# Transposes moved from the DMA queue to TensorE, the scan taken over -log a, and a second phase in another order

**Profiler page.** The page is one execution under the profiler, slowest core; times in us unless marked ns, Lnnn a source line. Parts: engine busy times, 40 slices in busy tenths (PEclk is TensorE's granted clock), DMA queues, the critical chain, the costliest instruction groups (busy, mean ns, idle before and its releaser), DMA issues.

```text
span 813.5 us, 12420 instructions; the slowest of 8 cores (805.8 to 813.5 us)
## 1 busy us (share of the span) xinstructions
PE 745.3 (92%) x3680; PEld 335.9 (41%) x3744; DVE 632.5 (78%) x926; ACT 565.7 (70%) x794; POOL 219.5 (27%) x422
## 2 busy tenths in 40 slices
PE   5797989898999979998979969999999999999994
PEld 4443434343444434443434424344444444444442
DVE  5658997979989997995989596786768778686624
ACT  4568777897978889788868647586763748554434
POOL 3101000010100103001000157374554737543413
PEclk8798999999999989999989988888888899999998
DMA  7998509057170533528965946466382645705112
GB/s 164 201 206 168 117 1 259 1 132 232 26 233 2 170 89 85 175 65 229 158 171 139 289 143 167 143 146 217 104 230 81 141 171 139 224 1 156 53 52 104
DMA packets 94851, 113.58 MB, mean 140 GB/s; under 512 B 65856, under 2 KB 69952, under 8 KB 94784
## 3 DMA queue, kind: packets, MB, share of 16 engines
q1 hardware_dynamic: 86448, 100.20, 42.7%
q0 software_dynamic: 8336, 12.58, 10.4%
HBM read 76.06 MB, written 33.55 MB: 135 GB/s over the span
## 4 chain that ended last, share of the span: by engine, by line
PE 48%; DVE 20%; issue 15%; ACT 9%; DMA 4%; POOL 3%; DVEq 1%; ACTq 0%; POOLq 0%; SPq 0%
PE PS L447 31%; PE PS L533 13%; DVE gb L905 7%; DMA w_a<-wr 3%; PE PS L420 3%; DVE dq L874 3%; ACT gb L609 2%; DVE ub L866 2%; DVE r L860 2%; ACT dq L617 2%; ACT junk L573 2%; DVE bnst L841 1%; ACT tb L588 1%; POOL tmp L283 1%; DMA xin<-x 1%
## 5 line engine op out<-in xcount | busy, mean ns | idle before, releaser
L533 PE MATMUL PS<-xc,w_a 128*128 128x512 bf16 x502 | 124.6, 411 | 13.1 <-DVE ob L997 7.1
L420 PE MATMUL PS<-xc,w_a 128*128 128x512 bf16 x502 | 115.3, 389 | 7.6 <-ACT xc L596 6.6
L447 PE MATMUL PS<-w_c,hb 128*128 128x512 bf16 x497 | 113.1, 385 | 7.8 <-ACT xc L596 6.3
L420 PE MATMUL PS<-xc,w_b 128*128 128x512 bf16 x504 | 113.2, 383 | 4.3 <-ACT r L581 3.8
L866 DVE TENSOR_TENSOR_SCAN ub<-r,ub,lcol 128x512 f32<-128x512 bf16 x64 | 82.2, 1284 | 7.5 <-DVE r L860 1.7
L533 PEld LDWEIGHTS PS<-xc,w_a 128*128 128x128 bf16 x512 | 53.1, 104 | 83.6 <-issue 51.7
L420 PEld LDWEIGHTS PS<-xc,w_a 128*128 128x128 bf16 x512 | 51.0, 100 | 70.7 <-issue 13.5
L573 ACT ACTIVATE junk<-ob 128x1024 bf16<-128x1024 f32 x32 | 33.5, 1047 | 66.3 <-DVE ob L997 66.2
L447 PEld LDWEIGHTS PS<-w_c,hb 128*128 128x128 bf16 x512 | 50.1, 99 | 71.2 <-issue 14.6
L420 PEld LDWEIGHTS PS<-xc,w_b 128*128 128x128 bf16 x512 | 50.1, 99 | 66.5 <-issue 8.3
L294 POOL TENSOR_SCALAR tmp<-mv 128x2 f32<-128x2 f32 x16 | 8.0, 501 | 256.9 <-DVE mv L844 256.7
(11 more groups left out here) (128 smaller groups left out, 1231.6 us busy)
## 6 DMA issues: line engine op xcount, KB each, us to landing
xin<-x SPq DMA_DIRECT2D x44, 512.0 KB, 7.0
qt<-y SPq DMA_DIRECT2D x32, 512.0 KB, 4.5
y<-ob SPq DMA_DIRECT2D x31, 512.0 KB, 4.0
y<-ob SPq DMA_DIRECT2D x7, 2048.0 KB, 11.9
ub<-x SPq DMA_DIRECT2D x12, 512.0 KB, 6.9
gb<-x SPq DMA_DIRECT2D x8, 512.0 KB, 9.3
w_a<-wr POOLq DMA_DIRECT2D x2, 1024.0 KB, 21.2
w_b<-wi POOLq DMA_DIRECT2D x2, 1024.0 KB, 30.2
```

The source lines that it names most:

```text
L420: mm = pe.matmul(bank(m), wsb[name][:, k, m * 128:(m + 1) * 128], xc[:, k, :], start=(k == 0), stop=(k == KC - 1))
L447: mm = pe.matmul(bank(j), act[:, k, s * 128:(s + 1) * 128], rhs(k)[:, half * 512:(half + 1) * 512], start=(k == 0), stop=(k == KC - 1))
L533: mm = pe.matmul(bank(m), wsb["fk"][:, k, m * 128:(m + 1) * 128], xk[:, k, :], start=(k == 0), stop=(k == KC - 1))
```

**Timings so far.**

| what | value |
|---|---|
| median of 3 runs | 816.56 us (815.86 to 829.63) |
| the profiled execution: its own time, its span | 815.08 us, 813.5 us |
| spans of the eight cores | 805.8 to 813.5 us |
| PE busy | 745.3 us (92%) |
| DVE busy | 632.5 us (78%) |
| ACT busy | 565.7 us (70%) |
| POOL busy | 219.5 us (27%) |

**Task.**

```python
# part 1, on LayerNorm(x)
x_conv = causal_depthwise_conv(x, conv_weight, conv_bias)      # 4 taps
r_t = sigmoid(x_conv @ Wr_w.T + Wr_b)
i_t = sigmoid(x_conv @ Wi_w.T + Wi_b)
a_t = sigmoid(log_a) ** (8.0 * r_t)
b_t = sqrt(clip(1.0 - a_t * a_t, 1e-6)) * (i_t * x_conv)
log_A = clip(cumsum(log(clip(a_t, 1e-7))), -80.0)
h = exp(log_A) * cumsum(b_t * exp(-log_A))
x = x + layernorm(rmsnorm(h @ out_w.T, norm_w))
# part 2, on LayerNorm(x)
xr = mu_r * x + (1 - mu_r) * x_prev                            # x_prev: one token back
xk = mu_k * x + (1 - mu_k) * x_prev
out = sigmoid(xr @ W_r.T) * (square(relu(xk @ W_k.T)) @ W_v.T)
x = x + layernorm(out)
```

**Change tried.**

- Each tile of 128 tokens is transposed on TensorE, as 8 transposes of 128x128 into one PSUM bank, and copied from there to the feature-major buffer. In phase 1 (and for the first chunk of phase 2) this stands between the two gates' matmuls, and ScalarE copies. In phase 2 it stands between the W_k and the W_r matmuls (for chunk 1 behind the last out_w product); ScalarE copies two tiles of a chunk and VectorE two, all four by ScalarE for chunk 1.
- The halves of the eight banks are gone through in an order that alternates from chunk to chunk in phase 1; in phase 2 the W_r and W_v groups go through banks 4 to 7 first.
- The scan runs over w = -log a. The sigmoid writes into the f32 buffer, one VectorE operation multiplies and clips it into bf16, and the scales of the exponentials become constants, so that one instruction does four feature groups (128x2048) where eight instructions per chunk were needed. The upper clip of the squared decay becomes a lower clip of w.
- The roots are taken in the same chunk, not at the start of the next.
- At the start of phase 2 the multiplications by the norm weight for chunk 2, its residual and one mix are put behind the eviction of chunk 0's W_v product; the last product with out_w is evicted to another buffer.

```diff
-                sp.dma_start_transpose(ln1F[:, :, HALO + s * 128:...], ln1[:, s, :]).then_inc(S["tr1%d" % s], 16)
-                sp.dma_start_transpose(fF[:, :, HALO + s * 128:...], n3[:, s, :]).then_inc(S["tr3%d" % s], 16)
...
+            def transpose(src, s, b):
+                for j in range(KC):
+                    mm = pe.transpose(tbank(b)[:, j * 128:(j + 1) * 128],
+                                      src[:, s, j * 128:(j + 1) * 128], ident[:, :])
+                return mm
...
-                for m in range(KC):
+                for m in order(c):
                     gate(c, "wr", "pr", m)
...
+                for s in range(SUB):
+                    b = 4 * side(c, 0) + s
+                    on.wait_ge("sgr", nth(c, b))
+                    if c < LAST:
+                        on.wait_ge("ln1", SUB * (c + 1) + s + 1)
+                        transpose(ln1, s, b).then_inc(S["pt1"], 1)
+                    else:
+                        on.wait_ge("n3", s + 1)
+                        transpose(n3, s, b).then_inc(S["pt3"], 1)
+                for m in order(c + 1):
+                    on.wait_ge("sgr", nth(c, m))
+                    if m // 4 == side(c, 0):
+                        if c < LAST:
+                            on.wait_ge("ev1", SUB * (c + 1) + m % 4 + 1)
...
                     gate(c, "wi", "pi", m)
...
+                if 1 <= c < LAST:                      # phase 2, between W_k and W_r
+                    for s in range(SUB):
+                        on.wait_ge("rl", 4 * c + s // 2 + 1)
+                        on.wait_ge("n3", SUB * (c + 1) + s + 1)
+                        transpose(n3, s, s).then_inc(S["pt3"], 1)
...
+            def evict_t1(c, s):
+                on.wait_ge("pt1", SUB * c + s + 1)
+                a.activation(ln1F[:, 0:KC, HALO + s * 128:...], tbank(4 * side(c - 1, 0) + s), AF.Copy,
+                             bias=0.0, scale=1.0).then_inc(S["ev1"], 1)
+            def evict_t3v(c, s):
+                on.wait_ge("pt3", SUB * c + s + 1)
+                v.tensor_copy(fF[:, 0:KC, HALO + s * 128:...], tbank(s)).then_inc(S["ev3v"], 1)
...
-                a.activation(ub[:, m, 1:CH + 1], r16[:, m, :], AF.Exp, bias=0.0,
-                             scale=lcol[:, 1, m:m + 1]).then_inc(S["es"], 1)
+                a.activation(ub[:, fs, 1:CH + 1], r16[:, fs, :], AF.Exp, bias=0.0, scale=-2.0
+                             ).then_inc(S["es"], 1)
...
-                v.tensor_single_scalar(r16[:, m, :], r16[:, m, :], lcol[:, 2, m:m + 1], ALU.min)
+                v.tensor_scalar(r16[:, m, :], ub[:, m, 1:CH + 1], lcol[:, 0, m:m + 1], -LOG_CLIP,
+                                ALU.mult, ALU.min).then_inc(S["cl"], 1)
...
-                v.tensor_single_scalar(ub[:, 4 * hf:4 * hf + 4, 1:CH + 1], ..., 1.0 - 1e-6, ALU.min)
+                v.tensor_single_scalar(r16[:, 4 * hf:4 * hf + 4, :], ..., W_MIN, ALU.max)
...
             for c in range(NCH):                       # VectorE, phase 2
                 if c == 0:
+                    shift_diff(1)
+                    mix_k(1)
+                    for j in groups(0):
+                        evict_v(0, j)
+                    mix_r(1)
+                    halo_f(1)
                     for s in range(SUB):
                         mul_q(2, s)
+                    for s in range(SUB):
+                        add_x2(2, s)
+                    continue
...
                 if c < LAST:
                     shift_diff(c + 1)
                     mix_k(c + 1)
-                    mix_r(c + 1)
-                    halo_f(c + 1)
                 evict_v(c, ...)                        # eight halves
+                if c < LAST:
+                    mix_r(c + 1)
+                    halo_f(c + 1)
```

More of the change, by code:

```diff
@@ L44, with side, order, nth @@
     "g_set", "v_set", "a_set",
-    "pt1", "pc", "pr", "pi", "po", "pk", "pf", "pv",
-    "ev1", "sgr", "sgi", "xc", "es", "eg", "sqrt", "hb", "oe", "sqo", "sqq",
+    "pt1", "pt3", "pc", "pr", "pi", "po", "pk", "pf", "pv",
+    "ev1", "ev3", "ev3v", "sgr", "sgi", "xc", "es", "eg", "sqrt", "hb", "oe", "sqo", "sqq",
     "sx", "rl", "sgf", "sv", "n4",
-    "bn", "bna", "ln1", "cl", "us", "dl", "uc", "t", "mn", "u", "hs", "hc", "q",
+    "bn", "bna", "ln1", "cl", "us", "dl", "uc", "t", "fl", "u", "hs", "hc", "q",
     "x2", "n3", "dd", "xkm", "xk", "xrm", "xr", "fh", "ka", "v", "y",
     "gst", "rs1", "hl1", "kq", "rs3", "rs4", "rs4v",
-) + tuple("lX%d%d" % (b, s) for b in range(3) for s in range(4)) + (
-    "tr10", "tr11", "tr12", "tr13", "tr30", "tr31", "tr32", "tr33")
+) + tuple("lX%d%d" % (b, s) for b in range(3) for s in range(4))
+def side(c, i):
+    return (c + i) % 2
+def order(c):
+    return [4 * side(c, i) + j for i in range(2) for j in range(4)]
+def nth(c, m):
+    return 8 * c + (m + 4 * (c % 2)) % 8 + 1
+def nth_i(c, m):
+    return 8 * c + (m + 4 * ((c + 1) % 2)) % 8 + 1
+def nth_half(c, hf):
+    return 2 * c + (hf + c) % 2 + 1
+def nth_half_i(c, hf):
+    return 2 * c + (hf + c + 1) % 2 + 1
+def groups(c):
+    return [4, 5, 6, 7, 0, 1, 2, 3] if c < LAST else list(range(8))
+def tiles(c):
+    return [2, 3, 0, 1] if c < LAST else [0, 1, 2, 3]
+def nth_g(c, j):
+    return 8 * c + groups(c).index(j) + 1
+def ev3_sem(c, s):
+    if c < 2:
+        return "ev3", SUB * c + s + 1
+    if s < 2:
+        return "ev3", 2 * SUB + 2 * (c - 2) + s + 1
+    return "ev3v", 2 * (c - 2) + s - 1
+def nth_s(c, s):
+    return SUB * c + tiles(c).index(s) + 1
 def build_nc():
@@ L478, in transpose_first @@
                     on.wait_ge("ev1", s - 1)
[L479 to L482, removed]
+                transpose(ln1, s, 6 + s % 2).then_inc(S["pt1"], 1)
             transpose_first(0)
@@ L535, in tensor_program @@
                     mm.then_inc(S["pk"], 1)
+                if 1 <= c < LAST:
[3 more added lines that the diff above has]
+                        transpose(n3, s, s).then_inc(S["pt3"], 1)
                 on.wait_ge("w_fr", 16)
                 on.wait_ge("xr", c + 1)
-                for j in range(8):
+                for j in groups(c) if c >= 1 else range(8):
                     on.wait_ge("rl", 4 * c + j // 2 + 1)
+                    if 1 <= c < LAST and j < SUB:
+                        on.wait_ge(*ev3_sem(c + 1, j))
                     token_group(xr_of[c % 2], fr, "pf", j)
@@ L545, in tensor_program @@
                         token_group(hb, ow, "po", j)
+                    for s in range(SUB):
+                        on.wait_ge("oe", SUB * LAST + s // 2 + 1)
+                        on.wait_ge("n3", SUB + s + 1)
+                        transpose(n3, s, s).then_inc(S["pt3"], 1)
                     on.wait_ge("w_fva", 16)
                     on.wait_ge("ka", 2)
-                    for j in range(8):
+                    for j in groups(0):
                         on.wait_ge("oe", SUB * LAST + j // 2 + 1)
+                        if j < SUB:
+                            on.wait_ge("ev3", SUB + j + 1)
                         fv_half(0, j, 0)
                     on.wait_ge("w_fvb", 16)
-                    for j in range(8):
+                    for j in groups(0):
                         fv_half(0, j, 1).then_inc(S["pv"], 1)
@@ L556, in tensor_program @@
                     on.wait_ge("ka", 2 * (c + 1))
-                    for j in range(8):
-                        on.wait_ge("sgf", 4 * c + j // 2 + 1)
+                    for j in groups(c):
+                        on.wait_ge("sgf", nth_s(c, j // 2))
                         token_group(ka, fv, "pv", j)
@@ L702, in scalar_program @@
             for c in range(NCH):
[L703 to L706, removed]
+                for m in order(c):
                     sig_r(c, m)
-                for m in range(KC):
-                    if m == 4 and c >= 1:
-                        for hf in range(2):
-                            cast_h(c - 1, hf)
-                    if m == 6:
+                for s in range(SUB):
+                    if c < LAST:
+                        evict_t1(c + 1, s)
+                    else:
+                        evict_t3(0, s)
+                for i, m in enumerate(order(c + 1)):
+                    if i == 4 and c >= 1:
+                        for n in range(2):
+                            cast_h(c - 1, side(c - 1, n))
+                    if i == 6:
                         for s in range(SUB):
@@ new lines, in scalar_program @@
+                    if i == 3 and c == 0:
+                        exp_s(0, 0)
+                        exp_g(0, 0)
+                if c == LAST - 1:
+                    square_x2(0, 0)
+                    square_x2(0, 1)
+                if c < LAST:
+                    for m in order(c + 1):
+                        evict_xc(c + 1, m)
+                first, second = side(c, 0), side(c, 1)
+                to = [j // 2 for j in order(c - 1)[::2]]
+                if c == 0:
+                    exp_s(0, 1)
+                    exp_g(0, 1)
```

(125 more changed lines are left out.)

367 lines of the change are left out of this document (164 added, 203 removed).

**Outcome.** Run time went up by 2.4%.

The changed kernel is slower: the ratio to the kernel before is 1.0243 [1.0214, 1.0273]. The profiled execution took 835.77 us, and its slowest cores, 0 and 1, have a span of 834.2 us. TensorE stands still in two places, in the first chunk and where phase 2 starts; together they cost more than the difference of some 20 us, and the rest of the kernel gained.

The account below looks back on a forecast made before the run. The prediction took TensorE to bound the kernel: 816.6 + 15 (phase 2 transposes) + 6 (phase 1, net) - 7 - 3 (waits at phase 2's start) = 827, called 824 us for waits reordering may remove from phase 1; range 800 to 848.

Parts of the forecast that it names:

- 21 us on the transposes: Both phases: the added TensorE transposes cost 15 us in phase 2 and 6 us net in phase 1.
- The start of phase 2, the step that failed: Start of phase 2: TensorE's waits of 7.1 and 5.4 us shrink, taking 7 and 3 us off.
- 7 us of waiting for the W_v eviction: Start of phase 2: TensorE's 7.1 us wait goes, as the work it lay behind now comes later.
- half of the 5.4 us for the first mix: Start of phase 2: half of TensorE's wait for the first mix goes, 3 us in the sum.
- The transposes' price: Each of 15 chunk steps: 32 transposes on TensorE taken at 2.2 us, between 1.8 and at most 3.7 us.
- The rival price of the prediction, 117 ns: All 15 sets: each transpose costs 117 ns, nothing absorbed, 863 us in all; slower by over 2% had 0.3.
- 15 us for phase 2: Phase 2: seven sets of transposes at 2.2 us, all paid because TensorE is busy throughout.
- 6 us net for phase 1: Phase 1: eight sets cost 18 us, 12 us absorbed by the DMA wait leaving and time in which scans lag.
- TensorE is full in phase 2 at either clock: Phase 2: TensorE is busy 49.6 of 50 us, so anything added to its queue lengthens the span.

**Why the prediction was wrong.**

The prediction was 824 us in a range of 800 to 848, most likely no change beyond 2%, with a chance of 0.3 for slower than that; the change came out 2.4% slower, 836 us. The range held by luck: the prediction put nothing, or a gain, on two places that cost 35.6 us on core 1, and put 21 us on the transposes, most of it in the rest, which came out 7.6 us shorter.

**What made the kernel slower.** Stalls of TensorE in two places, neither of them the transposes' own work. In chunk 0 core 1 stood 9.8 us for the half of the gate-i weight that is loaded last; where phase 2 starts it stood 9.3 us for the relu of chunk 0 and 18.0 us for chunk 2's normalised tiles and chunk 1's relu, both late by the same chain of work. With the weight's halves loaded in the order of use and competing loads held back, and nothing else, the kernel took 824 us; with chunk 2's chain of multiplication, squares and normalisation put back ahead alone 819 us; with both and chunk 1's multiplication put back 803.4 us, against 836 us for the change and 816 us before. That last kernel keeps every transpose on TensorE.

**The start of phase 2, the step that failed.** The prediction took 10 us off here: 7 us of waiting for the W_v eviction and half of the 5.4 us for the first mix. Both waits went, 7.1 and 4.9 us on core 1, but as waits and not as time. The work that was moved back to free the eviction, chunk 2's multiplication, is the head of a chain that ends in chunk 2's normalised tiles. With DMA transposes these tiles were waited for by a DMA queue, and on core 1 of the kernel before they were issued for transposing from 493.8 us on and first read at 511.9 us, so there was room for some lateness; with transposes on TensorE they are waited for in the middle of chunk 1's matmuls, and lateness stops everything behind them: 18.0 us. And where the mix had held up the W_k product, the W_r product now stood 9.3 us for a relu, since chunk 1's four multiplications (4.6 us) and four scans (4.8 us) had come ahead of the product on VectorE that this relu waits for; with the multiplications put back behind the scans 4.9 us were left. The prediction priced the waits that left and not what the moved work feeds. From chunk 0's W_k product to chunk 2's, the sum made the kernel some 3 us shorter (7 us less, two sets of transposes more); it got 16.8 us longer.

**The first chunk, put at nothing.** The prediction's sum has no term for it. The alternating order makes chunk 0's gate i start with the half of its weight that arrives last, and without the DMA transposes, which had held them back, the next x tiles and the out_w weight are asked for earlier (from 28 us on, 50 before) and share the DMA engines. Core 1 lost 18.8 us up to chunk 1: the 9.8 us wait, 2.8 us more for the 64 matmuls behind it at a lower clock, 1.8 us of transposes, 3.2 us more of waiting for the gate-i sigmoids, the rest in small pieces. With the halves swapped alone core 1's wait for this weight fell to 1.2 us, with the other loads held back alone to 3.7 us, and both together gave back 12 us of the time.

**The transposes' price was right, a little high.** Taken at 2.2 us per set of 32 (one chunk's), measured at 1.79 us, 56 ns each. The Trainium skill, "TensorE: Matmul & The Clock Gate", section "Wait — 56ns, not 53.3ns?", gives 55 to 56 ns as the step of matmuls of 128 columns at the full clock; the trace agrees. The Trainium skill, same page, "Part 4: PE-mode transpose", gives some 275 ns in a kernel's context for one transpose from its start to its end, which is not the step: here one lasts 219 ns by the profile at a granted clock of 1.00, and they follow each other every 56 ns. The Trainium skill says there too that the full clock doesn't engage for transposes; each set here stands in a stream of matmuls, so no run shows whether it would for transposes alone. The rival price of the prediction, 117 ns, is 1.87 us over 16, with the end of the last one in it, at a granted clock of 0.50, the lower level. That level came back behind the 18.0 us stall, where 16 took 1.86 us again; from start to start the next 16 took 1.66 us there, 104 ns each.

**What the transposes cost in the end.** The prediction had 15 us for phase 2, paid in full as TensorE was held to be full there, and 6 us net for phase 1. With every set done twice the steady chunks of both phases grew by the whole second set, so TensorE is full in the new kernel; yet phase 1 from chunk 1 to the first W_k matmul, with seven sets (12.5 us), is 0.2 us shorter than before, and phase 2 from chunk 2 on, with five (9.0 us), 7.4 us shorter. The first sets fell into time in which TensorE had stood. In that stretch of phase 1 it was idle for 24.8 us before and 14.0 after (core 1). How much of this is due to the wider exponentials, how much to the order of the scans or the leaving of the DMA transposes, was not run. In phase 2 no normalisation stands between the relus of a chunk any more; before, two stood between them and TensorE waited for relu over and over; this order by itself was not run. Core 1 of the kernel before, its wait for relu in total (17.2 us in 11 waits) and two stretches of phase 2 (busy us per engine, clock):

```profile
PE PS L447 <- ACT dq L658: 17.2, 11, 3.2
```

```profile
core 1: us, PE busy (x) PEld busy (x) DVE busy (x) ACT busy (x) POOL busy (x), PEclk, DMA share, GB/s
...
560.00:600.00 40.00, 37.72 (x174) 16.56 (x171) 31.60 (x60) 23.07 (x36) 23.91 (x45) 1.00 0.55 156
600.00:640.00 40.00, 37.97 (x163) 16.66 (x164) 34.47 (x61) 25.78 (x40) 23.39 (x39) 0.91 0.50 134
```

So the prediction's reading that TensorE is full in phase 2 at either clock was a second step that failed. It was read from the slowest core of the kernel before: up to about 650 us that core's clock of 0.81 stretched the matmuls, and its waits for relu make 1.4 us in all; the row at the full clock lies behind 700 us, where core 1 has no such wait left either. Core 7, at the same clock as core 6, waited 1.5 us for relu, and the six other cores 16.8 to 19.2 us; the change took these waits away. That the lower clock hid them on cores 6 and 7 is argued from this, not tried. With the stalls repaired the kernel is 12 us faster than before; the repairs are worth 33 us together.

**What to carry to other kernels.**

When work is moved later, follow what it feeds to the engine that will wait for it, and when a step moves from a side queue into the busiest engine's queue, everything it waits for comes onto the path. When an order of use is altered, look at the first pass, where the data are still being loaded: the load order must follow. Before calling an engine full, look at a core with the full clock, not only at the slowest one.

**What the runs showed of the hardware.**

A stall costs more than its length: in these two the granted clock fell, and it was still low when TensorE was at work again. The changed kernel, core 1, in and behind its stalls of 9.8 and 18.0 us, and later in phase 2:

```profile
core 1: us, PE busy (x) PEld busy (x) DVE busy (x) ACT busy (x) POOL busy (x), PEclk, DMA share, GB/s
...
50.00:56.00 6.00, 0.00 (x0) 0.00 (x0) 0.00 (x0) 0.00 (x0) 0.00 (x0) 0.65 1.09 152
56.00:65.00 9.00, 8.62 (x27) 3.39 (x28) 0.00 (x0) 1.76 (x3) 0.00 (x0) 0.66 1.03 154
...
513.00:532.00 19.00, 0.99 (x8) 0.52 (x7) 8.95 (x13) 11.69 (x22) 7.30 (x25) 0.58 0.46 146
532.00:542.00 10.00, 8.88 (x49) 5.10 (x47) 10.00 (x15) 10.00 (x14) 0.00 (x0) 0.60 0.42 144
...
600.00:650.00 50.00, 50.00 (x257) 23.64 (x256) 42.89 (x79) 35.89 (x55) 31.65 (x57) 1.00 0.45 148
```

Means of 0.66 and 0.60 behind the stalls say that the lower level, 1.2 GHz (0.50), was granted for most of those stretches, though TensorE was at work in them; the first 64 matmuls behind the 9.8 us wait took 16.76 us where 13.98 is usual. The Trainium skill, "TensorE: Matmul & The Clock Gate", section "What's actually happening", has the same two levels, the lower one following idle time; the rows agree.

In the kernel before, cores 6 and 7 had a clock of 0.85 and core 1 of 0.98 in the mean between 520 and 680 us; in the kernel with the loads, chunk 2's chain and chunk 1's multiplication put right (803.4 us) all eight cores had 1.00 between 520 and 760 us, though TensorE was as busy or busier (238.8 to 240 of 240 us, 238.5 and 240 on cores 6 and 7 before). On core 6 before, the clock was 0.81 in every 5 us from 490 to 645 us, with TensorE at work, which is neither of the two levels. Why the two cores ran at 0.81 before was not tried.
